# A new issue order for one step of a pipelined cross-attention and expert layer, with a transpose ring of four slots

## The chip, the cores and the metric

The kernel runs on one core of a Trainium2 chip. The metric is the device time of one execution in microseconds (us), here the median of three runs.

## The reference

32 samples, each with x of 256 tokens by 256 features and a context of 77 rows by 256. Everything is float32.

```
ln  = layernorm(layernorm(x)) * g_l + b_l          # 256 rows, the queries' side
xn  = layernorm(ctx) * g_x + b_x                   # 77 rows
q   = ln @ W_q;  k, v = split([xn; ln] @ W_kv)     # 333 keys, 4 heads of 64
sim = rmsnorm(q) * rmsnorm(k) / 8, masked over the context
x1  = x + softmax(sim) @ v @ W_out + b_out
h   = layernorm(x1)
w   = router(h)                                    # sigmoid scores, best group of 2, top 2 of 8 experts
out = x1 + sum_e w_e * relu(h @ up_e)^2 @ down_e + relu(h @ up_s)^2 @ down_s
```

Each expert has 128 inner features and the shared one has 512, so that there are twelve blocks of 128 features: four shared ones and eight experts.

## The kernel before

Every large product is made as three matmuls of reduced operands: each operand is split into a high part and a low part (the rest), and high by high, high by low and low by high are added up in PSUM (`split_product`, lines 261 to 263 of the profile). The high part is a copy on ScalarE (ACT) or VectorE (DVE), and the low part a subtraction on DVE or GpSimd (POOL).

The work is a software pipeline over the 32 samples, unrolled in full. Step b holds four things: the scores, the softmax and the product with v of sample b; the output projection and second layer norm of sample b; the whole expert layer of sample b-1 (`ffn(...)` on TensorE and ScalarE, `high` and `add` and `routing` on VectorE, `low` on GpSimd); and the first layer norm and q, k, v projections of sample b+1. Step 0 has no expert layer and step 31 no following sample. Each engine runs its own list, in an order written out by hand in its `step` function, and semaphores couple the lists. An engine runs its list strictly in order, so an operation that waits holds up everything behind it.

The pieces on TensorE (PE) that the change and the prediction name:

- `transpose_k`, `sum_q_squares`: the first pieces of a step (lines 321 and 309).
- `ffn("up", p)`: 12 matmuls of 256 columns into one of two banks; the first waits for both low parts of h, `x2_lo` (DVE, line 898). ScalarE takes the result twice (relu, square), VectorE makes `hid_hi` (line 981) and GpSimd `hid_lo` (line 1176).
- `ffn("shared", t)`: 12 matmuls that need `hid_hi` and `hid_lo` of the first two pairs. `ffn("down", e)`: 6 matmuls for one expert, which `add(e)` on VectorE weighs and adds (line 996).
- `score_pair`: the scores of two heads (lines 342 to 346); VectorE adds the mask and takes the row maximum, `mask_scores(b, u)` (line 830).
- `transpose_probs(b, u)`: three transposes (line 356) into a ring of three PSUM banks that the four score banks share. Transpose u of 0, 1 and 2 waits until VectorE has masked head 4 + u. ScalarE copies each to SBUF (`pt_out`, line 624), and `probs_times_v` takes them by pairs (line 370).
- `spread_inverse` (line 386) transposes the widened 1/sum, which ScalarE copies (`inv_t`); VectorE multiplies (`attn_out`, line 858), ScalarE takes the high part (`at_hi`, line 639), VectorE the low part (`attn_low`, line 864), and `project_out(b, t)` needs both.
- `project_kv(b+1, c)`: 6 matmuls of 512 columns for a third of the keys. The squares (ACT, line 594) of thirds 1 and 2 together are part 0 of `k_norms`, `k_scales` and `k_normalize`, and those of third 0 are part 1. `project_q` has 12 matmuls.
- `layer_norm2` on VectorE (lines 872 to 884) and `rstd_second` on GpSimd, then `normalize2` (line 891) make `x2_hat`, which `transpose_x2` (line 410) turns; then come `x2_high` on ScalarE and `x2_low` on VectorE.

In all steps but the last, the tail of VectorE's list is `layer_norm2`, `k_norms(0)`, `normalize2`, `k_norms(1)`, `k_normalize(0)`, `k_normalize(1)`, `q_low`, `x2_low`, `add(6)`, `q_norms`, `add(7)`; that of GpSimd is `rstd_second`, `k_scales(0)`, `k_scales(1)`. The transposed probabilities have eight slots in SBUF, laid over the buffer in which the up weights arrived.

Of the kernel before, what the change touches and what calls it, by code (L numbers as in the profile page):

```python
# [33 lines left out]
def build(nc, x, ctx_in, mask, g_x, b_x, g_l, b_l, q_gamma, k_gamma, w_q, w_kv, w_out, b_out,  # L34
# [3 lines left out]
    P = 128  # L38
# [5 lines left out]
    CH = 3  # L44
    KC = KEYS // CH
# [11 lines left out]
    with ExitStack() as stack:  # L57
# [60 lines left out]
        inv_wide = sb("inv_wide", [P, U, DH])  # L118
        PT_RING = 3
        SCORE_RING = 4  # L120
        PT_SB = 8
        probs_t = up_stage[0:KC, :, :].rearrange("p k n -> p (k n)").rearrange("p (r n) -> p r n", r=PT_SB)
        inv_t = sb("inv_t", [P, FT, S])
        attn = sb("attn", [P, FT, S])
        at_hi, at_lo = sb("at_hi", [P, FT, S], F32R), sb("at_lo", [P, FT, S], F32R)
# [131 lines left out]
        def _(pe):  # L257
# [91 lines left out]
            def transpose_probs(b, u):  # L349
                pe.wait_ge(prob_done, b * U + u + 1)  # L350
                if u < PT_RING:
                    pe.wait_ge(masked_done, b * U + SCORE_RING + u + 1)
                else:
                    pe.wait_ge(pt_done, b * U + u + 1 - PT_RING)
                for c in range(CH):
                    last = nc.tensor.transpose(attn_ps[0:KC, u % PT_RING, c * P:(c + 1) * P],  # L356
                                               probs[:, u, c * KC:(c + 1) * KC], ident[:])
                last.then_inc(pt_ps, 1)

            def probs_times_v(b, pair):  # L360
                t, ft = divmod(pair, FT)
                if pair == 0:
                    pe.wait_ge(masked_done, b * U + U)
                    pe.wait_ge(v_done, b * 2 + 2)
                pe.wait_ge(pt_done, b * U + 2 * pair + 2)
                cols = slice(ft * S + t * P, ft * S + (t + 1) * P)
                for c in range(CH):
                    for i in range(2):
                        h = 2 * ft + i
                        last = nc.tensor.matmul(attn_ps[i * DH:(i + 1) * DH, 3, cols],  # L370
                                                v_sb[:, c, h * DH:(h + 1) * DH],
                                                probs_t[:, (2 * pair + i) % PT_SB, c * P:(c + 1) * P],
                                                start=(c == 0), stop=(c == CH - 1))
                last.then_inc(pv_ps, 1)
# [100 lines left out]
            def step(b, experts, following):  # L475
                first = isinstance(b, int) and b == 0
                f, f_first = (b - 1, isinstance(b, int) and b == 1)

                def ffn(what, n):
                    if experts:  # L480
                        if what == "up":
                            up(f, n, f_first)
                        elif what == "shared":
                            down_shared(f, n, f_first)
                        else:
                            down_expert(f, n, f_first)

                transpose_k(b)
                sum_q_squares(b, first)
                ffn("up", 0)  # L490
                ffn("up", 1)
                if experts:
                    router(f)
                score_pair(b, 0, experts)
                ffn("up", 2)
                score_pair(b, 1, experts)
                ffn("up", 3)
                score_pair(b, 2, experts)
                ffn("shared", 0)
                ffn("shared", 1)  # L500
                score_pair(b, 3, experts)
                transpose_probs(b, 0)
                transpose_probs(b, 1)
                ffn("down", 0)
                transpose_probs(b, 2)
                transpose_probs(b, 3)
                ffn("up", 4)
                probs_times_v(b, 0)
                probs_times_v(b, 1)
                ffn("down", 1)  # L510
                transpose_probs(b, 4)
                transpose_probs(b, 5)
                ffn("down", 2)
                ffn("up", 5)
                transpose_probs(b, 6)
                ffn("down", 3)
                if following:
                    transpose_ln(b + 1, experts)
                transpose_probs(b, 7)
                ffn("down", 4)  # L520
                spread_inverse(b, following)
                probs_times_v(b, 2)
                probs_times_v(b, 3)
                if following:
                    project_kv(b + 1, 1)
                ffn("down", 5)
                project_out(b, 0, following)
                project_out(b, 1, following)
                if following:
                    project_kv(b + 1, 2)  # L530
                    project_kv(b + 1, 0)
                    project_q(b + 1)
                ffn("down", 6)
                transpose_x2(b)
                ffn("down", 7)


            pe.wait_ge(consts, 1)
# [25 lines left out]
        def _(act):  # L564
# [54 lines left out]

            def pt_out(b, u, first):  # L620
                act.wait_ge(pt_ps, b * U + u + 1)
                if not first:
                    act.wait_ge(pv_ps, b * PV + (u - PT_SB) // 2 + 1)
                nc.scalar.activation(probs_t[:, u % PT_SB, :], attn_ps[0:KC, u % PT_RING, 0:CH * P],  # L624
                                     ACT.Copy).then_inc(pt_done, 1)
# [38 lines left out]
            def step(b, experts, following):  # L664
                first = isinstance(b, int) and b == 0
                f, f_first = b - 1, isinstance(b, int) and b == 1
                ffn = (lambda p: hidden(f, p, f_first)) if experts else (lambda p: None)
                if first:

                    act.wait_ge(up_in, DMA)  # L670
                    split_hi(1, up_hi[:], up_stage[:])
                k_high(b, first)
                ffn(0)
                if first:
                    act.wait_ge(down_in, DMA)
                    split_hi(2, down_hi[:], down_stage[:])
                ffn(1)
                if experts:
                    router_exp(f, f_first)
                ffn(2)  # L680
                for u in range(4):
                    softmax(b, u, first)
                pt_out(b, 0, first)
                ffn(3)
                pt_out(b, 1, first)
                pt_out(b, 2, first)
                softmax(b, 4, first)
                pt_out(b, 3, first)
                softmax(b, 5, first)
                ffn(4)  # L690
                softmax(b, 6, first)
                pt_out(b, 4, first)
                softmax(b, 7, first)
                pt_out(b, 5, first)
                ffn(5)
                if following:
                    ln_full(b + 1, False)
                pt_out(b, 6, first)
                pt_out(b, 7, first)
                inverse_out(b, first)  # L700
                attn_high(b, 0, first)
                attn_high(b, 1, first)
                if following:
                    for part in range(2):
                        k_squares(b + 1, part, False)
                        v_out(b + 1, part, False)
                    q_out(b + 1, False)
                x2_high(b, first)
# [18 lines left out]
        def _(dve):  # L727
# [275 lines left out]
            def step(b, experts, following):  # L1003
# [65 lines left out]
                    ln_high(b + 1, False)  # L1069
                add(4)  # L1070
                attn_out(b, first)
                attn_low(b, 0)
                attn_low(b, 1)
                add(5)
                layer_norm2(b, first)
                if following:
                    k_norms(b + 1, 0, False)
                normalize2(b, first)
                if following:
                    k_norms(b + 1, 1, False)  # L1080
                if following:
                    k_normalize(b + 1, 0, False)
                    k_normalize(b + 1, 1, False)
# [47 lines left out]
        def _(pool):  # L1131
# [47 lines left out]
            def step(b, experts, following):  # L1179
                first = isinstance(b, int) and b == 0  # L1180

                def low(p):
                    if experts:
                        hidden_low(b - 1, p)

                q_scales(b, first)
                residual(b, first)
                for p in range(4):
                    low(p)
                if following:  # L1190
                    rstd_first(b + 1, False)
                low(4)
                low(5)
                if following:
                    ln_low(b + 1)
                rstd_second(b, first)
                if following:
                    k_scales(b + 1, 0, False)
                    k_scales(b + 1, 1, False)


# [65 lines left out]
```

## Time and profile before

| what | value |
|---|---|
| median of 3 runs | 1296.0 us (1295.01 to 1296.02) |
| the profiled execution, its own time | 1296.0 us |
| its span | 1294.1 us |
| mean granted TensorE clock | 0.989 |
| busy share of the span | PE 94%, DVE 81%, ACT 58%, POOL 42% |
| DMA | 19 GB/s of HBM traffic over the span |

How to read the rows below. A row of the timeline is the start in us, the time in us, the engine, the line, the operation, the tile written and the tiles read, the shapes, the count of merged instructions, and in square brackets the idle time before it with what released it. PEld is TensorE's weight load, which runs ahead of its matmul. Matmuls overlap: one of 256 columns is shown with 0.28 us and the next starts about 0.12 us after it, so the work of a piece is read from start to start. A row of the windows is the stretch, its length, busy time and count of instructions of PE, PEld, DVE, ACT and POOL, the granted TensorE clock as a share of full speed, the DMA share and GB/s. The steps between step 1 and step 30 repeat within some hundredths of a us; the step shown begins at 606.65 us.

### The profile page before, as it was taken

The page shows a single profiled execution, that of the slowest core. Times are in us where ns is not written, and L with a number is a line of the kernel's source. Part 1 is how long each engine was busy: PE and PEld are TensorE (multiplying, and loading weights), DVE is VectorE, ACT ScalarE, POOL GpSimd, SP SyncE. Part 2 cuts the span into 40 slices and gives each one's busy share as a digit, 9 for nine tenths or more (in the row PEclk, how much of TensorE's full clock was granted, in tenths as well). Part 3 has the DMA queues.
Part 4 walks back from the last instruction along what each step waited for, and adds up shares of the span by engine and source line. Part 5 has one row for each costly group of instructions (what it writes and reads, how often), then busy time and mean ns, then how long its engine had stood idle before and what let it go on. Part 6 is the DMA issues. An engine that isn't in the chain of part 4 may idle for free.

```text
span 1294.1 us, 29594 instructions
## 1 busy us (share of the span) xinstructions
PE 1218.2 (94%) x10176; PEld 1105.8 (85%) x10176; DVE 1048.6 (81%) x3561; ACT 752.5 (58%) x1733; POOL 539.6 (42%) x477
## 2 busy tenths in 40 slices
PE   3799999999999999999999999999999999999987
PEld 2589888889888888888888888888888888988876
DVE  3778888888888888888888888888888888888875
ACT  3566556666555666556656556656556566555652
POOL 3244454344344344444344444344444344344332
PEclk9799999999999999999999999999999999999998
DMA  4000000000000000000000000000000000000000
GB/s 145 12 12 21 20 20 10 12 21 20 21 20 16 5 21 20 20 20 20 2 21 20 20 20 20 2 21 20 20 20 20 2 21 21 20 20 20 2 9 17
DMA packets 28227, 25.84 MB, mean 20 GB/s; under 512 B 6640, under 2 KB 27536, under 8 KB 28080
## 3 DMA queue, kind: packets, MB, share of 16 engines
q1 hardware_dynamic: 27744, 23.83, 5.8%
q8 instruction: 82, 1.34, 0.4%
q0 software_dynamic: 336, 0.14, 0.2%
q14 instruction: 65, 0.53, 0.1%
HBM read 15.57 MB, written 8.39 MB: 19 GB/s over the span
## 4 chain that ended last, share of the span: by engine, by line
PE 60%; DVE 18%; issue 14%; ACT 7%; POOL 1%; DMA 1%; DVEq 0%; POOLq 0%; ACTq 0%
PE up_ps L261 8%; PE up_ps L263 7%; PE attn_ps L370 7%; PE up_ps L262 7%; PE attn_ps L356 4%; PE attn_ps L261 4%; PE down_ps L261 4%; DVE masked L830 4%; PE attn_ps L262 3%; PE attn_ps L263 3%; ACT relu L662 3%; PE down_ps L262 3%; PE down_ps L263 3%; ACT relu_sb L657 3%; DVE acc L996 2%
## 5 line engine op out<-in xcount | busy, mean ns | idle before, releaser
L1176 POOL TENSOR_TENSOR hid_lo<-relu,hid_hi 128x512 fp32r<-128x512 f32 x192 | 247.3, 1288 | 417.1 <-DVE hid_hi L981 417.1
L261 PE MATMUL down_ps<-down_hi,hid_hi 128*128 128x256 f32 x768 | 236.1, 307 | 5.1 <-issue 3.0
L996 DVE SCALAR_TENSOR_TENSOR acc<-down_ps,route_w,acc 128x256 f32<-128x256 f32 x512 | 221.6, 475 | 13.9 <-PE down_ps L263 13.5
L261 PE MATMUL up_ps<-x_hi,up_hi 128*128 128x256 f32 x768 | 227.7, 296 | 3.4 <-issue 0.4
L262 PE MATMUL down_ps<-down_lo,hid_hi 128*128 128x256 f32 x768 | 216.3, 282 | 0.0
L263 PE MATMUL down_ps<-down_hi,hid_lo 128*128 128x256 f32 x768 | 216.1, 281 | 0.0
L262 PE MATMUL up_ps<-x_lo,up_hi 128*128 128x256 f32 x768 | 216.1, 281 | 0.0
L263 PE MATMUL up_ps<-x_hi,up_lo 128*128 128x256 f32 x768 | 215.7, 281 | 0.0
L617 ACT ACTIVATE probs<-masked,neg_max,q_scale 128x333 f32<-128x333 f32 x256 | 168.3, 658 | 73.7 <-DVE neg_max L837 73.7
L657 ACT ACTIVATE relu_sb<-up_ps 128x512 f32<-128x512 f32 x192 | 114.6, 597 | 105.8 <-PE up_ps L263 99.2
L981 DVE CAST hid_hi<-relu 128x512 fp32r<-128x512 f32 x192 | 124.6, 649 | 56.6 <-ACT relu L662 56.4
L261 PEld LDWEIGHTS down_ps<-down_hi,hid_hi 128*128 128x128 f32 x768 | 145.7, 190 | 19.5 <-issue 17.6
L261 PEld LDWEIGHTS up_ps<-x_hi,up_hi 128*128 128x128 f32 x768 | 146.4, 191 | 18.1 <-issue 13.2
L262 PEld LDWEIGHTS down_ps<-down_lo,hid_hi 128*128 128x128 f32 x768 | 145.9, 190 | 1.2
L262 PEld LDWEIGHTS up_ps<-x_lo,up_hi 128*128 128x128 f32 x768 | 146.0, 190 | 0.0
L263 PEld LDWEIGHTS up_ps<-x_hi,up_lo 128*128 128x128 f32 x768 | 145.8, 190 | 0.0
L263 PEld LDWEIGHTS down_ps<-down_hi,hid_lo 128*128 128x128 f32 x768 | 145.4, 189 | 0.0
L624 ACT ACTIVATE up_stage<-attn_ps 111x384 f32<-111x384 f32 x256 | 117.8, 490 | 43.6 <-PE attn_ps L356 43.5
L1133 POOL TENSOR_TENSOR rstd<-var,minus_half 128x2 f32<-128x2 f32 (+1 forms) x64 | 51.4, 803 | 204.2 <-DVE var L884 191.7
L662 ACT ACTIVATE relu<-relu_sb 128x512 f32<-128x512 f32 x192 | 121.3, 632 | 6.1
L356 PE MATMUL attn_ps<-ident,probs 128*111 128x128 f32 x768 | 117.1, 283 | 7.9 <-DVE row_max L830 7.9
L830 DVE CUSTOM_DVE_ANT_0 masked<-attn_ps,mask_row 128x333 f32<-128x333 f32 x256 | 118.1, 498 | 0.3 <-issue 0.3
(147 smaller groups left out, 2821.5 us busy)
## 6 DMA issues: line engine op xcount, KB each, us to landing
x_in<-in_x SPq DMA_DIRECT2D x32, 256.0 KB, 2.8
out<-acc SPq DMA_DIRECT2D x32, 256.0 KB, 2.1
c_in<-in_ctx SPq DMA_DIRECT2D x32, 77.0 KB
up_stage<-in_up_t SPq DMA_DIRECT2D x1, 1536.0 KB, 12.9
down_stage<-in_down_t SPq DMA_DIRECT2D x1, 1536.0 KB, 15.3
mask_in<-in_mask SPq DMA_DIRECT2D x32, 9.6 KB, 2.6
w_stage<-in_w_kv SPq DMA_DIRECT2D x1, 512.0 KB, 5.8
w_stage<-in_w_q SPq DMA_DIRECT2D x1, 256.0 KB, 5.0
```

What stands on the lines that cost most here:

```text
L261: nc.tensor.matmul(out_ap, s_hi, m_hi, start=first, stop=False)
L262: nc.tensor.matmul(out_ap, s_hi, m_lo, start=False, stop=False)
L263: return nc.tensor.matmul(out_ap, s_lo, m_hi, start=False, stop=last)
L356: last = nc.tensor.transpose(attn_ps[0:KC, u % PT_RING, c * P:(c + 1) * P], probs[:, u, c * KC:(c + 1) * KC], ident[:])
L617: nc.scalar.activation(probs[:, u, :], masked[:, u, :], ACT.Exp, bias=neg_max[:, u:u + 1], scale=q_scale[:, u:u + 1], accum_out=row_sum[:, ...
L624: nc.scalar.activation(probs_t[:, u % PT_SB, :], attn_ps[0:KC, u % PT_RING, 0:CH * P], ACT.Copy).then_inc(pt_done, 1)
L657: nc.scalar.activation(relu_sb[:, p % 2, :], up_ps[:, p % 2, :], ACT.Relu).then_inc(relu_done, 1)
L662: nc.scalar.activation(relu2[:, p % 2, :], relu_sb[:, p % 2, :], ACT.Square).then_inc(relu2_done, 1)
L830: nc.vector.tensor_tensor_reduce(masked[:, u, :], attn_ps[:, u % SCORE_RING, 0:KEYS], mask_row[:], 1.0, -MASKED, ALU.add, ALU.max, row_max ...
L981: nc.vector.tensor_copy(hid_hi[:, p % HID_RING, :], relu2[:, p % 2, :]).then_inc(hid_hi_done, 1)
L996: nc.vector.scalar_tensor_tensor(acc[:, t, :], down_ps[:, (e + 1) % 2, t * D:(t + 1) * D], route_w[:, t, e:e + 1], acc[:, t, :], ALU.mult, ...
L1176: nc.gpsimd.tensor_tensor(hid_lo[:, p % HID_RING, :], relu2[:, p % 2, :], hid_hi[:, p % HID_RING, :], ALU.subtract).then_inc(hid_lo_done, 1)
```

## The change

The probabilities' ring goes from eight slots to four and gets a buffer of its own, with the waits that four slots need. The lists of all four computing engines are reordered within the step: on TensorE the shared products and `up(3)` change places around the scores, transposes are spread singly between expert pieces, `down(5)` comes ahead of `spread_inverse`, third 2 of the keys ahead of the second output projection, and `down(7)` ahead of `transpose_x2`.

```diff
-        PT_SB = 8
-        probs_t = up_stage[0:KC, :, :].rearrange("p k n -> p (k n)").rearrange("p (r n) -> p r n", r=PT_SB)
+        PT_SB = 4
+        probs_t = sb("probs_t", [KC, PT_SB, CH * P])
...
                 score_pair(b, 1, experts)
-                ffn("up", 3)
+                ffn("shared", 0)
                 score_pair(b, 2, experts)
-                ffn("shared", 0)
                 ffn("shared", 1)
                 score_pair(b, 3, experts)
                 transpose_probs(b, 0)
+                ffn("up", 3)
                 transpose_probs(b, 1)
                 ffn("down", 0)
                 transpose_probs(b, 2)
-                transpose_probs(b, 3)
                 ffn("up", 4)
                 probs_times_v(b, 0)
-                probs_times_v(b, 1)
+                transpose_probs(b, 3)
                 ffn("down", 1)
                 transpose_probs(b, 4)
+                ffn("down", 2)
+                probs_times_v(b, 1)
                 transpose_probs(b, 5)
-                ffn("down", 2)
                 ffn("up", 5)
+                ffn("down", 3)
+                if following:
+                    transpose_ln(b + 1, experts)
+                probs_times_v(b, 2)
                 transpose_probs(b, 6)
-                ffn("down", 3)
-                if following:
-                    transpose_ln(b + 1, experts)
+                ffn("down", 4)
                 transpose_probs(b, 7)
-                ffn("down", 4)
+                ffn("down", 5)
                 spread_inverse(b, following)
-                probs_times_v(b, 2)
                 probs_times_v(b, 3)
                 if following:
                     project_kv(b + 1, 1)
-                ffn("down", 5)
                 project_out(b, 0, following)
+                if following:
+                    project_kv(b + 1, 2)
                 project_out(b, 1, following)
                 if following:
-                    project_kv(b + 1, 2)
                     project_kv(b + 1, 0)
                     project_q(b + 1)
                 ffn("down", 6)
+                ffn("down", 7)
                 transpose_x2(b)
-                ffn("down", 7)
...
             def pt_out(b, u, first):
                 act.wait_ge(pt_ps, b * U + u + 1)
-                if not first:
+                if not first or u >= PT_SB:
                     act.wait_ge(pv_ps, b * PV + (u - PT_SB) // 2 + 1)
...
                 pt_out(b, 1, first)
+                softmax(b, 4, first)
                 pt_out(b, 2, first)
-                softmax(b, 4, first)
-                pt_out(b, 3, first)
                 softmax(b, 5, first)
                 ffn(4)
+                pt_out(b, 3, first)
                 softmax(b, 6, first)
...
                 attn_out(b, first)
+                add(5)
                 attn_low(b, 0)
                 attn_low(b, 1)
-                add(5)
+                if following:
+                    k_norms(b + 1, 0, False)
                 layer_norm2(b, first)
                 if following:
-                    k_norms(b + 1, 0, False)
+                    k_norms(b + 1, 1, False)
                 normalize2(b, first)
-                if following:
-                    k_norms(b + 1, 1, False)
...
                 low(5)
                 if following:
                     ln_low(b + 1)
+                    k_scales(b + 1, 0, False)
                 rstd_second(b, first)
                 if following:
-                    k_scales(b + 1, 0, False)
                     k_scales(b + 1, 1, False)
```

## Rows read from the trace of the kernel before

**Rows 1.** The page: the span.

```profile
span 1294.1 us, 29594 instructions
```

**Rows 2.** Busy time by windows: one whole step, and a stretch of step 1.

```profile
606.65:645.34 38.69, 37.70 (x321) 34.27 (x320) 32.49 (x112) 23.25 (x54) 16.66 (x14) 1.00 0.05 17
...
66.00:68.00 2.00, 2.00 (x10) 2.00 (x11) 0.70 (x2) 0.00 (x0) 2.00 (x2) 0.50 0.00 0
```

**Rows 3.** The waits: TensorE's longest, us in total, times, longest.

```profile
PE up_ps L386 <- DVE inv_wide L850: 20.3, 31, 1.2
```

**Rows 4.** Timeline of TensorE, first half of the step.

```profile
608.29 0.36 PE L261 MATMUL up_ps<-x_hi,up_hi 128*128 128x256 f32 x1
...
611.10 0.17 PE L421 MATMUL attn_ps<-gate_parts,x_hi 128*128 128x16 f32 x1
...
614.92 0.38 PE L261 MATMUL up_ps<-x_hi,up_hi 128*128 128x256 f32 x1
...
616.52 0.42 PE L342 MATMUL attn_ps<-k_hi,q_hi 64*128 64x334 f32 x2
...
620.86 0.91 PE L356 MATMUL attn_ps<-ident,probs 128*111 128x128 f32 x6
```

**Rows 5.** Timeline of the weight loads: the step's two waits.

```profile
622.72 0.60 PEld L356 LDWEIGHTS attn_ps<-ident,probs 128*111 128x111 f32 x5 [0.43 <-issue]
...
633.51 0.42 PEld L386 LDWEIGHTS up_ps<-ident,inv_wide 128*128 128x128 f32 x4 [0.84 <-DVE inv_wide L850]
```

**Rows 6.** Timelines of GpSimd and VectorE: what the shared products and transposes wait for.

```profile
614.02 1.29 POOL L1176 TENSOR_TENSOR hid_lo<-relu,hid_hi 128x512 fp32r<-128x512 f32 x1 [0.36 <-DVE hid_hi L981]
...
619.91 0.49 DVE L830 CUSTOM_DVE_ANT_0 masked<-attn_ps,mask_row 128x333 f32<-128x333 f32 x1
...
622.09 0.50 DVE L830 CUSTOM_DVE_ANT_0 masked<-attn_ps,mask_row 128x333 f32<-128x333 f32 x1
```

**Rows 7.** Timeline of TensorE, second half: third 1, output projection, third 2, next step.

```profile
635.66 0.46 PE L261 MATMUL attn_ps<-w_hi,ln_hi 128*111 128x512 f32 x1
...
637.84 0.28 PE L261 MATMUL up_ps<-w_hi,at_hi 128*128 128x256 f32 x1
...
639.25 0.40 PE L261 MATMUL attn_ps<-w_hi,ln_hi 128*111 128x512 f32 x1
...
645.34 0.76 PE L321 MATMUL attn_ps<-ident,k_rms 111*128 111x111 f32 x6
```

**Rows 8.** Timeline, all engines: from attention output to projection, this step and the last.

```profile
636.91 0.76 DVE L864 TENSOR_TENSOR at_lo<-attn,at_hi 128x256 fp32r<-128x256 f32 x2 [0.48 <-ACT at_hi L639]
...
638.04 0.88 DVE L996 SCALAR_TENSOR_TENSOR acc<-down_ps,route_w,acc 128x256 f32<-128x256 f32 x2 [0.36 <-PE down_ps L263]
...
1253.17 1.53 PE L370 MATMUL attn_ps<-up_stage,v_sb 111*64 111x128 f32 x24
...
1256.55 0.36 PE L261 MATMUL up_ps<-w_hi,at_hi 128*128 128x256 f32 x1 [0.94 <-DVE at_lo L864]
```

**Rows 9.** Timeline of VectorE and GpSimd: the tails of two steps.

```profile
606.85 0.68 DVE L780 TENSOR_TENSOR q_lo<-up_ps,q_hi 128x512 fp32r<-128x512 f32 x1
...
607.77 0.41 DVE L898 TENSOR_TENSOR x_lo<-up_ps,x_hi 128x256 fp32r<-128x256 f32 x1
...
639.45 0.69 DVE L872 TENSOR_TENSOR x<-up_ps,x_res 128x512 f32<-128x512 f32 x1 [0.54 <-PE up_ps L263]
...
641.25 0.17 DVE L884 TENSOR_SCALAR var<-mv 128x2 f32<-128x2 f32 x1
641.48 0.69 DVE L795 TENSOR_REDUCE k_sum<-k_sq 111x8 f32<-111x512 f32 x1
...
642.29 0.74 DVE L891 TENSOR_SCALAR x_hat<-x,mv,rstd 128x256 f32<-128x256 f32 x2
...
642.45 2.71 POOL L1133 TENSOR_TENSOR k_scale<-k_norm,minus_half 111x8 f32<-111x8 f32 x2 [0.25 <-DVE k_norm L800]
...
644.23 0.69 DVE L810 TENSOR_TENSOR k_rms<-attn_ps,k_scale 111x512 f32<-111x512 f32 x1 [0.67 <-POOL k_scale L1133]
```

More of the change, by code:

```diff
@@ L505, in step @@
                 transpose_probs(b, 2)
-                transpose_probs(b, 3)
                 ffn("up", 4)
                 probs_times_v(b, 0)
-                probs_times_v(b, 1)
+                transpose_probs(b, 3)
                 ffn("down", 1)
                 transpose_probs(b, 4)
+                ffn("down", 2)
+                probs_times_v(b, 1)
                 transpose_probs(b, 5)
-                ffn("down", 2)
                 ffn("up", 5)
-                transpose_probs(b, 6)
                 ffn("down", 3)
@@ L518, in step @@
                     transpose_ln(b + 1, experts)
+                probs_times_v(b, 2)
+                transpose_probs(b, 6)
+                ffn("down", 4)
                 transpose_probs(b, 7)
-                ffn("down", 4)
+                ffn("down", 5)
                 spread_inverse(b, following)
-                probs_times_v(b, 2)
                 probs_times_v(b, 3)
```

## The prediction, on record before the changed kernel was run

> **What bounds the kernel now.** I read the page first: the span [rows 1]. Then the windows, for one step [rows 2]: TensorE is busy for 37.70 of 38.69 us at the full granted clock (1.00, 2.4 GHz). So most of a step is TensorE's own work, and an order can win only its waits. Then the waits: the longest is that for the widened inverse, 20.3 us over 31 steps [rows 3]. Last the timelines of every engine through one step, because a sum of busy time doesn't say how far a piece can move. In the weight loads two waits stand out, 0.43 us at `transpose_probs(2)` and 0.84 us at `spread_inverse` [rows 5]. A third hides in the seam of two steps: `up(0)` starts at 608.29 [rows 4], and the second half of `x2_low` ends at 607.77 + 0.41 = 608.18 [rows 9]. After a change of operands 0.11 us from VectorE's end to the matmul is what a released wait looks like, so VectorE sets the start of `up(0)`; in PE's own pace it would come about 0.28 earlier. All three together are 1.55 us a step: that is what any order could win, some 47 us over 30 steps.
>
> So two loops are close together: TensorE's work, and a loop on VectorE that runs from `x2_low` through `add(6)`, `high(0)`, `high(1)` and the router to the masked scores. The change leaves VectorE's list from `x2_low` to `mask_scores(7)` as it was. So I lay the new step out from `up(0)`, with the durations of the old one.
>
> **First stretch, `up(0)` to the first probabilities' transpose.** Before, `transpose_probs(0)` starts 620.86 - 608.29 = 12.57 us after `up(0)` [rows 4]. It needs head 4 masked; that ends at 619.91 + 0.49 [rows 6]. For head 6 the mask ends at 622.09 + 0.50 = 622.59 [rows 6] and the weight load follows at 622.72 [rows 5], so a wait costs 0.13 to 0.17 more. Thus the transpose can't start before 620.57, or 12.28 after `up(0)`, whatever TensorE has left out ahead of it. In the new order TensorE is there earlier: `up(3)`, 616.52 - 614.92 = 1.60 us with its change of kind [rows 4], has gone behind the transpose. It gains 0.29 us and must idle for the rest. A part of that idling shows already at `ffn("shared", 0)`, which now stands where `up(3)` stood, at 614.92, and needs `hid_lo(1)`, which ends at 614.02 + 1.29 = 615.31 [rows 6]: a wait of about 0.5. The other 0.6 us stands at `transpose_probs(0)`. This piece is **-0.29**. Were the mask out of the way, TensorE would arrive at 619.9, which bounds the gain at 0.9.
>
> **Second stretch, to the end of `project_kv(1)`.** Everything from `transpose_probs(0)` to `project_out(0)` took 637.84 - 620.86 = 16.98 us [rows 4, 7], of which 1.27 are the two waits [rows 5]. Both go: when `transpose_probs(2)` comes 3.2 us after the first transpose, head 6 has been masked; and `spread_inverse` comes behind `down(5)`, a transpose and a `probs_times_v` more, at about 14.6 us after the first transpose, while the inverse, which waits for `high(5)` and `add(3)` on VectorE, is there at about 13.8. `up(3)` is added with 1.60, and one more change between transposes and split products with about 0.1 (12 matmuls at 2.81/24 = 0.117 are 1.40, against 1.60 with a change on each side [rows 4]). 16.98 - 1.27 + 1.60 + 0.1 is 17.4: **+0.42**. The moved transposes, the four slots and ScalarE's order I cost at nothing: the cover is TensorE's own list. `pt_out(3)`, now behind `ffn(4)`, ends about 0.9 us before `probs_times_v(1)`; `pt_out(4)` starts some 1.2 us after `probs_times_v(0)` has freed its slot; both halves of `transpose_ln` pass, the second by about 0.1. If one of these misses it costs tenths of a us a step.
>
> **Third, the wait at `project_out(0)`.** The last step before shows this chain bare: `probs_times_v` ends at 1253.17 + 1.53 = 1254.70, and the projection starts at 1256.55, after a wait for `at_lo` [rows 8]. That is 1.85 us. `add(5)` now stands between `attn_out` and `attn_low`. It takes 0.88, but `attn_low` waited 0.48 for ScalarE's high part there anyway [rows 8], so it adds about 0.25: 2.1 us. Before, two pieces covered this: third 1 and `down(5)`, 637.84 - 635.66 = 2.18 [rows 7]. Now only third 1 does, 2.18 less six matmuls, 1.46. TensorE waits **+0.6** (at least 0.4 without `add(5)`'s share).
>
> **Fourth, the tail.** Time from `project_out(0)`: before, to the next `up(0)`, 645.34 - 637.84 = 7.50 to `transpose_k` [rows 7] and 1.64 on, 9.14. In the new order third 2 ends 2.1 us after the start, the second half of the projection at 2.8, third 0 at 4.2, `project_q` at 5.65, `down(6)` and `down(7)` at 7.1. On VectorE, `k_norms(0)` is now ahead of `layer_norm2`. ScalarE's squares are ready at 2.9, the reduction of 0.69 [rows 9] and its small follower end at 3.84, and the residual add, which could start at 3.0, starts at 3.76. From there to the start of `x2_hat` is 642.29 - 639.45 = 2.84, and 0.74 to its end [rows 9]: 7.35. GpSimd is not in the way: the first `k_scales` (1.7 of the 2.71 [rows 9]) runs from 3.9 to 5.7, and the variance, 1.80 behind the add, comes then. `transpose_x2` waits until 7.45 (0.35 late). `k_normalize(0)`, 0.69 [rows 9], ends at 7.97, so `transpose_k` starts at 8.07 (0.25 late again). Then `k_normalize(1)` 8.3, `q_low` to 8.9, and from the start of `q_low` to the end of `x2_low` 608.18 - 606.85 = 1.33 [rows 9]: 9.56. `up(0)` starts at 9.67, again released by VectorE. This is 9.67 - 9.14 = **+0.53**. Before, `down(7)` behind `transpose_x2` covered this; that cover is gone.
>
> **The sum.** -0.29 + 0.42 + 0.6 + 0.53 is 1.26 us a step, 39.95 against 38.69. Thirty steps (1 to 30) give 37.8; step 0 has the tail alone (+0.3: its other waits are longer than the moves), the last step the `add(5)` share and a little more (+0.4). The span goes from 1294.1 to 1332.6; the profiled execution has 1.9 us around it and is itself the median of 1296.0, so 1334.
>
> **Rivals.**
> (a) Faster, chance 7%. TensorE's list in the new order without any wait in the tail and at the projection is 39.95 - 0.6 - 0.8 = 38.5, for the first stretch stays with the mask: 0.15 less than before, 1291. It needs the low part of the attention output 0.6 us earlier and `x2_hat` and the normalized keys 0.4 to 0.6 earlier than the rows give. For it speaks that the first `k_scales` leaves the chain at the seam; against it, that `k_norms(0)` delays `layer_norm2` by as much as it frees. Between 38.6 and 38.8 lies no change, 5%.
> (b) Half of it, 22%: my waits at the projection and the tail are too long by half, because the small operations overlap more than where they stood. 0.6 to 0.7 less a step: 1305 to 1322.
> (c) The forecast, 55%, 1323 to 1346.
> (d) The four slots or `transpose_ln` hold ScalarE or TensorE by 0.3 us or more, 6%: 1347 to 1360.
> (e) The clock, 5%. The new step idles in six places, about 2.4 us in all. In step 1, after step 0's waits, ten matmuls took 2.00 us at a granted clock of 0.50 [rows 2], 1.2 GHz, where the full clock takes 0.117 each [rows 4]. One such stretch each step would cost at least 1.0 us: 1364 and more. Against it: waits of 0.43 and 0.84 in a step left 1.00. The Trainium skill (TensorE: Matmul & The Clock Gate, "HAM oscillation — how this bites in real kernels") describes a kernel in which the waits of every round let the clock fall each time.
>
> The range leaves out (a) and (e), most of no change, and the ends of (b) and (d): 1308 to 1348. About 0.2%, 2.6 us, is what a measurement of this kernel can tell from no change: faster by more 0.07, within 0.05, slower 0.88.
>
> **What would show it.** In the profile after: a step of about 40 us; the wait for the widened inverse gone, and that for head 6; in their place waits of TensorE for `hid_lo` (0.5) at the shared product, for the mask (0.6) at the first transpose, for `at_lo` (0.6) at the projection, for `x2_hat` (0.35), and for `k_rms` (0.25). `transpose_probs(0)` should stand 12.3 us after `up(0)`, `project_out(0)` 18.0 after that, and the next `up(0)` 9.7 after that. I am wrong if `at_lo` is ready when third 1 ends, or if `up(0)` comes less than 9.2 us after the projection.

## The result: 3.2% slower, and the profile after

The changed kernel takes 1336.9 us, median of four runs (1335.6 to 1338.2), against 1295.6 before in the same series: ratio 1.032, 95% interval 1.0305 to 1.0335. That is 41.3 us more. The prediction was 1334, 38 more. In experiments 5 and 11 one run of four took 2348.9 and 2688.1 us, for a cause that stays open, and is left out of the ratios and medians below.

The page, the windows for one whole step (from `up(0)` to the next `up(0)`; columns as in [rows 2]) and the waits of TensorE:

```profile
span 1335.5 us, 29598 instructions
...
587.89:627.93 40.04, 38.48 (x318) 34.15 (x319) 31.98 (x112) 23.46 (x55) 16.57 (x14) 1.00 0.05 17
```

```profile
PE attn_ps L356 <- ACT probs L618: 17.1, 30, 0.6
PE up_ps L261 <- DVE at_lo L865: 16.5, 31, 2.1
...
PE down_ps L261 <- issue: 12.5, 31, 0.9
```

A step takes 40.04 us against 38.69 [rows 2], at the same granted clock of 1.00; read over five steps it is 40.06 against 38.68 (single steps are 0.25 to 0.35 longer in both kernels). 30 steps by 1.38 are 41 us, the whole difference. VectorE, ScalarE and GpSimd do as much per step as before within 0.6 us. TensorE's busy time rises by 0.78 us, from 37.70 [rows 2] to 38.48, though its matmuls are the same: a row of 256 columns is shown with 0.28 us where the next one can start 0.12 after it, so a part of each wait is counted as busy. The wait for the widened inverse [rows 3] is gone and three others, in 30 or 31 steps each, are there.

TensorE's timeline through the step:

```profile
587.89 0.36 PE L261 MATMUL up_ps<-x_hi,up_hi 128*128 128x256 f32 x1
...
600.16 0.55 PE L356 MATMUL attn_ps<-ident,probs 128*111 128x128 f32 x3 [0.57 <-ACT probs L618]
...
602.21 0.36 PE L261 MATMUL down_ps<-down_hi,hid_hi 128*128 128x256 f32 x1
...
603.00 0.49 PE L356 MATMUL attn_ps<-ident,probs 128*111 128x128 f32 x3
...
615.38 0.88 PE L370 MATMUL attn_ps<-probs_t,v_sb 111*64 111x128 f32 x12
616.19 0.48 PE L261 MATMUL attn_ps<-w_hi,ln_hi 128*111 128x512 f32 x1
...
618.32 0.35 PE L261 MATMUL up_ps<-w_hi,at_hi 128*128 128x256 f32 x1 [0.49 <-DVE at_lo L865]
...
627.93 0.36 PE L261 MATMUL up_ps<-x_hi,up_hi 128*128 128x256 f32 x1
```

| stretch | before, us | forecast, us | after, us |
|---|---|---|---|
| `up(0)` to `transpose_probs(0)` | 12.57 | 12.28 | 12.27 |
| on to `project_out(0)` | 16.98 | 18.0 | 18.16 |
| on to the next `up(0)` | 9.14 | 9.67 | 9.61 |
| step | 38.69 | 39.95 | 40.04 |

The weight loads of that step that idled longest, and the two ahead of `transpose_x2` and `transpose_k`; against the two of [rows 5]:

```profile
594.98 0.19 PEld L261 LDWEIGHTS down_ps<-down_hi,hid_hi 128*128 128x128 f32 x1 [0.63 <-issue]
...
600.13 0.38 PEld L356 LDWEIGHTS attn_ps<-ident,probs 128*111 128x111 f32 x3 [0.82 <-ACT probs L618]
...
618.28 0.19 PEld L261 LDWEIGHTS up_ps<-w_hi,at_hi 128*128 128x128 f32 x1 [0.91 <-issue]
...
625.69 0.20 PEld L410 LDWEIGHTS attn_ps<-ident,x_hat 128*128 128x128 f32 x2 [0.27 <-DVE x_hat L892]
...
626.29 0.58 PEld L321 LDWEIGHTS attn_ps<-ident,k_rms 111*128 111x128 f32 x6 [0.18 <-DVE k_rms L811]
```

All five places were forecast; the sixth, `up(0)`, is read below. What ended the waits is read on the other engines' timelines (GpSimd and then VectorE in the first stretch, then VectorE at the projection and in the tail):

```profile
593.62 1.28 POOL L1177 TENSOR_TENSOR hid_lo<-relu,hid_hi 128x512 fp32r<-128x512 f32 x1 [0.36 <-DVE hid_hi L982]
...
599.51 0.49 DVE L831 CUSTOM_DVE_ANT_0 masked<-attn_ps,mask_row 128x333 f32<-128x333 f32 x1
...
616.97 0.87 DVE L997 SCALAR_TENSOR_TENSOR acc<-down_ps,route_w,acc 128x256 f32<-128x256 f32 x2
617.76 0.75 DVE L865 TENSOR_TENSOR at_lo<-attn,at_hi 128x256 fp32r<-128x256 f32 x2
...
627.41 0.42 DVE L899 TENSOR_TENSOR x_lo<-up_ps,x_hi 128x256 fp32r<-128x256 f32 x1
```

`hid_lo(1)` ends at 594.90 and the shared product's weights load at 594.98. The mask of head 4 ends at 600.00 and the transpose's load starts at 600.13. The name behind that wait, ScalarE's exponential, is not the cause: the kernel makes this transpose wait for the exponential of head 0 and for the mask of head 4. The first was over at 598.09, and the one that happened to end near the wait belongs to head 3. The last low part of h ends at 627.83 and `up(0)` starts at 627.93, 0.10 later, as before (0.11).

### The profile page after: what moved, and what is told of

It is laid out like the page before. It is cut to its first block, busy times and chain, and to the rows that moved or that the text cites. A ratio compares the mean times of both kernels' runs of the same rounds, so it can differ in the third digit from the quotient of the medians.

```text
span 1335.5 us, 29598 instructions
## 1 busy us (share of the span) xinstructions
PE 1243.6 (93%) x10176; PEld 1102.9 (83%) x10176; DVE 1036.1 (78%) x3561; ACT 759.3 (57%) x1733; POOL 536.4 (40%) x477
## 4 chain that ended last, share of the span: by engine, by line
PE 40%; issue 25%; DVE 13%; ACT 12%; POOL 9%; DMA 1%; DVEq 0%; ACTq 0%; POOLq 0%
PE up_ps L261 6%; PE attn_ps L356 6%; PE up_ps L263 6%; PE up_ps L262 6%; ACT probs L618 5%; PE attn_ps L370 4%; POOL k_scale L1134 4%; ACT relu L663 3%; ACT relu_sb L658 3%; DVE masked L831 3%; POOL ln_lo L1145 3%; DVE acc L997 2%; PE attn_ps L309 2%; PE down_ps L261 2%; PE down_ps L262 2%
## 5 line engine op out<-in xcount | busy, mean ns | idle before, releaser
L1134 POOL TENSOR_TENSOR k_scale<-k_norm,minus_half 111x8 f32<-111x8 f32 x64 | 84.6, 1322 | 200.5 <-DVE k_norm L801 200.5
L625 ACT ACTIVATE probs_t<-attn_ps 111x384 f32<-111x384 f32 x256 | 123.8, 485 | 57.2 <-PE attn_ps L356 57.2
L356 PE MATMUL attn_ps<-ident,probs 128*111 128x128 f32 x768 | 137.5, 290 | 17.9 <-ACT probs L618 17.1
L356 PEld LDWEIGHTS attn_ps<-ident,probs 128*111 128x111 f32 x768 | 101.4, 177 | 42.7 <-ACT probs L618 36.6
```

Source lines behind the costliest of these rows:

```text
L1134: nc.gpsimd.tensor_tensor(dst, src, minus_half[0:src.shape[0], 0:src.shape[1]], ALU.pow).then_inc(done, 1)
```

## The experiments

Each ratio is to the kernel before on the same chip, with its 95% interval. The intervals are about 0.0015 to each side, so the difference of two ratios is known to about 0.002, some 3 us; the step times tell smaller differences. The step is read from the trace over five steps or more, from one `sum_q_squares` to another. Single undos start from the changed kernel (1.0320, 40.06 us).

| kernel | ratio | interval | us, median | step, us |
|---|---|---|---|---|
| before | 1 | | 1295.6 | 38.68 |
| changed | 1.0320 | 1.0305 to 1.0335 | 1336.9 | 40.06 |
| 1, ring of eight | 1.0321 | 1.0306 to 1.0337 | 1337.7 | 40.07 |
| 2, down(5) and add(5) back | 1.0279 | 1.0263 to 1.0294 | 1332.2 | 39.93 |
| 3, front back | 1.0261 | 1.0246 to 1.0276 | 1329.8 | 39.84 |
| 4, pairs back | 1.0244 | 1.0227 to 1.0261 | 1328.0 | 39.71 |
| 5, tail back | 1.0238 | 1.0221 to 1.0255 | 1326.0 | 39.69 |
| 6, transpose_x2 ahead of down(7) | 1.0325 | 1.0310 to 1.0341 | 1338.1 | 40.10 |
| 7, before with the new front | 1.0124 | 1.0107 to 1.0141 | 1312.0 | 39.23 |
| 8, add(5) back | 1.0261 | 1.0246 to 1.0276 | 1330.0 | 39.87 |
| 9, only the middle new | 1.0149 | 1.0134 to 1.0164 | 1314.3 | 39.31 |
| 10, before, inverse covered | 0.9858 | 0.9843 to 0.9873 | 1276.3 | 38.11 |
| 11, and the mask covered | 0.9802 | 0.9783 to 0.9822 | 1268.4 | 37.84 |
| 12, front and pairs back | 1.0131 | 1.0112 to 1.0151 | 1310.7 | 39.17 |

**1. The ring of eight.**

```diff
-        PT_SB = 4
-        probs_t = sb("probs_t", [KC, PT_SB, CH * P])
+        PT_SB = 8
+        probs_t = up_stage[0:KC, :, :].rearrange("p k n -> p (k n)").rearrange("p (r n) -> p r n", r=PT_SB)
...
-                if not first or u >= PT_SB:
+                if not first:
```

> The changed kernel with the ring of eight slots over the up weights' buffer, all four lists in the new order. Theory of the covers (the order of TensorE's list has taken the work away that hid waits on other engines): nothing changes, 1337 within 2 us, since ScalarE copied into the ring of four 1.2 us after the slot came free. Rival, the ring of four holds ScalarE and through it TensorE: a good part of the 41 us comes back, 1325 or less.

1.0321: no difference from the changed kernel. The four slots and the new buffer cost nothing.

**2. down(5) back as a cover of the projection.**

```diff
-                ffn("down", 5)
                 spread_inverse(b, following)
...
                     project_kv(b + 1, 1)
+                ffn("down", 5)
                 project_out(b, 0, following)
...
-                add(5)
                 attn_low(b, 0)
                 attn_low(b, 1)
+                add(5)
```

> The changed kernel with down(5) back between the third 1 of the keys and the projection, and add(5) back behind the two low parts (both together, since add(5) waits for down(5) and would hold the low parts). Theory of the covers: the projection no longer waits for the low part (0.6 us a step), the widened inverse is just ready when spread_inverse comes; 0.6 to 0.75 us a step, 1314 to 1319. Rival, the wait only moves to spread_inverse as in the kernel before (0.8 us): no gain or 5 us more, 1337 to 1342.

5 us in place of 18 to 23. The projection no longer waits, but the wait went to two other places, neither of them the one the rival named. Weight loads and GpSimd in one step of this kernel:

```profile
612.18 1.76 POOL L1145 TENSOR_TENSOR ln_lo<-ln_t,ln_hi 128x333 fp32r<-128x333 f32 x2 [0.47 <-DVE ln_hi L776]
...
612.82 0.64 PEld L370 LDWEIGHTS attn_ps<-probs_t,v_sb 111*64 111x64 f32 x12 [0.38 <-ACT probs_t L625]
...
614.01 0.17 PEld L261 LDWEIGHTS attn_ps<-w_hi,ln_hi 128*111 128x111 f32 x1 [0.56 <-issue]
```

Third 1 of the keys needs `ln_lo`, which ends at 613.94, and the last product with v waits for the eighth copy. `down(5)` in its new place had covered these two. My expectation had looked only at the inverse and the low part of the attention output.

**3. The front back.**

```diff
                 score_pair(b, 1, experts)
+                ffn("up", 3)
+                score_pair(b, 2, experts)
                 ffn("shared", 0)
-                score_pair(b, 2, experts)
                 ffn("shared", 1)
                 score_pair(b, 3, experts)
                 transpose_probs(b, 0)
-                ffn("up", 3)
                 transpose_probs(b, 1)
```

> The changed kernel with TensorE's list from score_pair(1) to transpose_probs(1) as before (up(3) ahead of the scores, both shared products together, transposes 0 and 1 together). Theory of the covers: the waits for hid_lo (0.6) and for the mask of head 4 (0.8) go, the wait for the mask of head 6 (0.4) comes back; transposing head 2 falls 14.5 us after up(0) as before in place of 15.1; 0.65 us a step, 1317. Rival, the lone transposes and lone products are what costs (changes between kinds of matmuls): only one of the lone transposes goes, 0.1 us a step, 1334.

8 us (0.22 us a step), between theory (0.65) and rival (0.1). `transpose_probs(2)` did come 14.46 us after `up(0)`, as said. The rest was lost further on, in GpSimd's and the weight loads' timelines:

```profile
601.24 1.29 POOL L1177 TENSOR_TENSOR hid_lo<-relu,hid_hi 128x512 fp32r<-128x512 f32 x1 [6.15 <-DVE hid_hi L982]
...
602.60 0.19 PEld L261 LDWEIGHTS down_ps<-down_hi,hid_hi 128*128 128x128 f32 x1 [0.32 <-issue]
```

`down(2)` now waits for `hid_lo(3)`, which ends at 602.53. VectorE's list sets that time in every one of these kernels: `hid_lo(3)` ends 18.8 us after `up(0)` (here at 583.75), so that `down(2)` can't start before 18.9. The new middle has put `down(2)` ahead of `probs_times_v(1)` and `transpose_probs(5)`; in the changed kernel the late front hides that. Whether this is right is tested by 9 and 12.

**4. Pairs back.**

```diff
                 transpose_probs(b, 2)
+                transpose_probs(b, 3)
                 ffn("up", 4)
                 probs_times_v(b, 0)
-                transpose_probs(b, 3)
+                probs_times_v(b, 1)
                 ffn("down", 1)
                 transpose_probs(b, 4)
+                transpose_probs(b, 5)
                 ffn("down", 2)
-                probs_times_v(b, 1)
-                transpose_probs(b, 5)
                 ffn("up", 5)
...
+                pt_out(b, 3, first)
                 softmax(b, 5, first)
                 ffn(4)
-                pt_out(b, 3, first)
                 softmax(b, 6, first)
```

> The changed kernel with transposes 2 and 3, 4 and 5 and the first two products with v side by side again, on TensorE and for pt_out(3) on ScalarE; the front, down(5) and the tail stay new. Theory of the covers: about 0.1 us a step for fewer changes of kind, 1334. Rival, the lone pieces are the cost: in the profile after, a lone product with v takes 0.81 us and half of a pair 0.73, so 0.3 us a step or more, 1328 or less.

10 us, 0.35 a step: the rival was right here. No wait of TensorE went, so these are the lone pieces themselves. From the transpose of head 2 to `up(5)` the changed kernel takes 6.03 us (603.00 to 609.03) and this one 5.76 (638.03 to 643.79), with the same pieces in between. In the changed kernel the product of one pair takes 0.81 us, start to start (604.84 to 605.64), and the weight load of what follows a lone product idles for 0.17 us. Two products side by side have that idle load once. The lone transposes that follow an expert piece, as at 603.00, show none. First three rows of the changed kernel, then two of this one:

```profile
604.84 0.88 PE L370 MATMUL attn_ps<-probs_t,v_sb 111*64 111x128 f32 x12
605.64 0.58 PE L356 MATMUL attn_ps<-ident,probs 128*111 128x128 f32 x3
...
609.03 0.37 PE L261 MATMUL up_ps<-x_hi,up_hi 128*128 128x256 f32 x1
```

```profile
638.03 0.82 PE L356 MATMUL attn_ps<-ident,probs 128*111 128x128 f32 x6
...
643.79 0.29 PE L261 MATMUL up_ps<-x_hi,up_hi 128*128 128x256 f32 x1
```

The weight loads of the changed kernel behind lone products:

```profile
605.64 0.38 PEld L356 LDWEIGHTS attn_ps<-ident,probs 128*111 128x111 f32 x3 [0.17 <-ACT probs L618]
...
608.70 0.38 PEld L356 LDWEIGHTS attn_ps<-ident,probs 128*111 128x111 f32 x3 [0.17 <-ACT probs L618]
...
612.69 0.38 PEld L356 LDWEIGHTS attn_ps<-ident,probs 128*111 128x111 f32 x3 [0.17 <-issue]
```

**5. The tail back.**

```diff
                 project_out(b, 0, following)
-                if following:
-                    project_kv(b + 1, 2)
                 project_out(b, 1, following)
                 if following:
+                    project_kv(b + 1, 2)
                     project_kv(b + 1, 0)
...
-                ffn("down", 7)
                 transpose_x2(b)
+                ffn("down", 7)
...
-                if following:
-                    k_norms(b + 1, 0, False)
                 layer_norm2(b, first)
                 if following:
-                    k_norms(b + 1, 1, False)
+                    k_norms(b + 1, 0, False)
                 normalize2(b, first)
+                if following:
+                    k_norms(b + 1, 1, False)
...
-                    k_scales(b + 1, 0, False)
                 rstd_second(b, first)
                 if following:
+                    k_scales(b + 1, 0, False)
```

> The changed kernel with the whole tail as before: both halves of the output projection side by side, then thirds 2 and 0, transpose_x2 ahead of down(7), k_norms(0) behind layer_norm2 and the first k_scales behind rstd_second. Theory of the covers: from project_out(0) to the next up(0) 9.14 us in place of 9.61, so 0.45 us a step, 1323. Rival, the tail's moves balance each other (the key norms leave the chain by as much as they delay the second layer norm): 1337.

10.6 us by the ratios, 0.37 a step, against 0.45: the theory's side.

**6. transpose_x2 alone.**

```diff
-                ffn("down", 7)
                 transpose_x2(b)
+                ffn("down", 7)
```

> The changed kernel with transpose_x2 ahead of down(7) again, and nothing else. The prediction said that down(7) behind transpose_x2 had covered the low part of h and that this cover is gone; then it should come back: 0.5 us a step, 1322. Against it stands the layout of the step: x2_hat sets the transpose and VectorE's list the low part, wherever down(7) stands; then nothing changes, 1337 to 1339. I take the second for likelier.

1.0325: no change. The second reading is right, and my prediction's remark on the cover of `down(7)` was wrong.

**7. The new front alone, on the kernel before.** The edit is that of experiment 3, the other way round.

> The kernel before with the front alone as changed (shared products apart ahead of the scores, up(3) between transposes 0 and 1). Theory of the covers: transposing head 2 comes 15.1 us after up(0) in place of 14.5, and all that follows with it, because the wait at spread_inverse is for up(5) and moves along: 0.65 us a step, 1316. Rival, that wait of 0.84 us takes the delay up: 1296.

16 us, 0.55 a step (0.65 forecast). The wait for the inverse is still there at its full size (0.63 us on the matmuls; before, 20.3 us over 31 steps [rows 3], 0.65 each), so nothing absorbed the delay:

```profile
600.24 0.66 PE L386 MATMUL up_ps<-ident,inv_wide 128*128 128x128 f32 x4 [0.63 <-DVE inv_wide L850]
```

**8. add(5) alone.**

```diff
-                add(5)
                 attn_low(b, 0)
                 attn_low(b, 1)
+                add(5)
```

> The changed kernel with add(5) behind the two low parts again. Theory of the covers: the low part comes 0.2 to 0.25 us earlier, and the projection waits so much less: 1330. Rival, ScalarE's high part sets the time and add(5) fills a gap of VectorE: 1337.

1330.0, 0.19 us a step: the theory's number. It is no less than experiment 2 gained with this and another edit (0.13 a step), so `down(5)` behind third 1 is by itself no gain in the changed kernel.

**9. Only the middle new.** The edits of experiments 2, 3 and 5 together.

> The changed kernel with the front, the place of down(5) and add(5), and the tail as before. What is left new is the middle: the ring of four, transposes and products with v spread singly, and one product with v ahead of spread_inverse. Theory of the covers plus a cost of lone pieces: 38.69 us a step less the wait at spread_inverse (0.84), plus about 0.4 at third 1, which then waits for ln_lo, plus 0.3 for lone pieces: 38.55, so 1292; 1285 to 1300. Rival, something in the middle itself costs most of the 41 us: 1315 or more.

1314.3, just short of the rival's 1315 and far from the theory's 1292. The step has waits of 0.38 and 0.57 at the last product and at third 1, as in 2, and `down(2)` again starts 18.9 us after `up(0)` (here at 617.47), behind `hid_lo(3)`:

```profile
634.95 1.28 POOL L1176 TENSOR_TENSOR hid_lo<-relu,hid_hi 128x512 fp32r<-128x512 f32 x1 [6.14 <-DVE hid_hi L981]
...
636.30 0.19 PEld L261 LDWEIGHTS down_ps<-down_hi,hid_hi 128*128 128x128 f32 x1 [0.26 <-issue]
...
645.41 0.17 PEld L261 LDWEIGHTS attn_ps<-w_hi,ln_hi 128*111 128x111 f32 x1 [0.57 <-issue]
```

In the kernel before, `down(2)` came 19.5 after `up(0)` without a wait, and 10.0 us before the projection; here, with a product and a lone transpose moved behind it, 11.3 before. My expectation had left out this wait, although experiment 3 had shown it.

**10 and 11. Two orders that cover the waits.** On the kernel before:

```diff
                 ffn("down", 4)
-                spread_inverse(b, following)
                 probs_times_v(b, 2)
+                spread_inverse(b, following)
                 probs_times_v(b, 3)
+                ffn("down", 5)
                 if following:
                     project_kv(b + 1, 1)
-                ffn("down", 5)
```

> The kernel before with probs_times_v(2) ahead of spread_inverse, and down(5) ahead of third 1 in place of behind it. Theory of the covers: the first covers the wait for the inverse (0.84), the second covers that for ln_lo, which would come next, and the projection keeps both pieces as cover for its low part (2.18 against 1.85): 0.7 us a step, 1274. Rival, as in experiment 2 the wait moves on to third 1 or the last product with v: 1290 to 1296.

And with it:

```diff
                 ffn("down", 0)
+                ffn("up", 4)
                 transpose_probs(b, 2)
                 transpose_probs(b, 3)
-                ffn("up", 4)
+                ffn("down", 1)
                 probs_times_v(b, 0)
                 probs_times_v(b, 1)
-                ffn("down", 1)
...
-                pt_out(b, 2, first)
                 softmax(b, 4, first)
+                pt_out(b, 2, first)
                 pt_out(b, 3, first)
```

> The same, and up(4) ahead of transposes 2 and 3, down(1) ahead of the first products with v, and on ScalarE softmax 4 ahead of pt_out(2). Theory of the covers: up(4) covers the wait for the mask of head 6 (0.4), and one change of kind goes: 0.4 to 0.5 us a step below the kernel without it, 1260. Rival, down(2) then comes before its hid_lo, which VectorE's list fixes at 18.9 us after up(0): the gain is cut to 0.2 us a step, 1268.

0.9858 and 0.9802: 18 and 26 us faster than the kernel before. The first came near its forecast (1276.3 against 1274). The second is the best kernel of this study, 1268.4 us. In its step no weight load idles more than 0.24 us (before: 0.43 and 0.84 [rows 5]):

```profile
607.38 0.71 PEld L356 LDWEIGHTS attn_ps<-ident,probs 128*111 128x111 f32 x6 [0.21 <-issue]
...
619.85 0.42 PEld L386 LDWEIGHTS up_ps<-ident,inv_wide 128*128 128x128 f32 x4 [0.24 <-DVE inv_wide L850]
...
620.44 0.63 PEld L370 LDWEIGHTS attn_ps<-up_stage,v_sb 111*64 111x64 f32 x12 [0.17 <-ACT up_stage L624]
```

The gain over 10, 0.27 a step, lies between theory and rival, but not for the rival's reason: `down(2)` starts at 613.85, after its `hid_lo(3)` (612.28 + 1.28 = 613.56). That is 0.44 us earlier in the step than in 10 (19.05 after `up(0)` against 19.49), the whole wait for the mask. The next piece gives part of it back:

```profile
615.43 0.87 DVE L996 SCALAR_TENSOR_TENSOR acc<-down_ps,route_w,acc 128x256 f32<-128x256 f32 x2
...
616.42 0.19 PEld L261 LDWEIGHTS down_ps<-down_hi,hid_hi 128*128 128x128 f32 x1
```

`down(3)` writes the bank that `add(1)` on VectorE reads, and its weight load starts 0.12 us after `add(1)` ends (616.30). The transpose ahead of it takes 0.42 us, start to start, against 0.25 in 10, though no idle time is shown. Another 0.07 goes to `spread_inverse`, whose load idles 0.24 for the inverse (0.17 in 10). These are again times of VectorE's list.

**12. Front and pairs together.**

> The changed kernel with the edits of experiments 3 and 4 together: the front as before, and transposes and first products with v in pairs as before; down(5), add(5) and the tail stay new. In experiments 3 and 9 down(2) waited for hid_lo(3), which VectorE's list gives 18.9 us after up(0); in the changed kernel down(2) stands too early in its list but comes late because the front is late, so that undoing the front alone gains 7 us. Theory: two covers are lost that overlap; with both undone down(2) falls 19.5 us after up(0) and waits no more, and the front gives its full 0.65 us a step beside the 0.3 of the pairs: 1308 (1304 to 1312). Rival, the two simply add up as measured one by one (7 and 9 us): 1321.

1.0131. Against the changed kernel that is 0.0189, 24.5 us, where the two alone gave 8 and 10. The theory said 28, the rival 16. The trace has the mask's wait of the kernel before and no wait at `down(2)`, whose weight load stands at 635.71, after `hid_lo(3)` (633.71 + 1.28 = 634.99). The row at 634.36 is `down(1)`:

```profile
630.64 0.71 PEld L356 LDWEIGHTS attn_ps<-ident,probs 128*111 128x111 f32 x6 [0.42 <-issue]
634.36 0.19 PEld L261 LDWEIGHTS down_ps<-down_hi,hid_hi 128*128 128x128 f32 x1 [0.17 <-issue]
...
635.71 0.19 PEld L261 LDWEIGHTS down_ps<-down_hi,hid_hi 128*128 128x128 f32 x1
```

## Why the prediction was right, and where it was not

**The first stretch** held to 0.01 us. VectorE's list from `x2_low` to the mask of head 4 is the same in both kernels, and so the first transpose can't come before 12.27. Moving `up(3)` behind it takes 1.4 us of work away from a stretch in which TensorE has to wait anyway and puts it where TensorE is the bound. Experiment 7 gives the new front alone, with what it does further on: 16 us on the kernel before. Taking it back in the changed kernel gives 8 (experiment 3), so it has no single share of the 41.

**The second stretch** came out 0.15 too short. Its end, third 1's, is near the forecast (616.19 + 1.44 = 617.63, 17.47 after the first transpose against 17.4), but two terms in it were mis-sized against each other. "The moved transposes, the four slots and ScalarE's order I cost at nothing", with 0.1 for one more change of kind, is the step that failed: the lone pieces cost 0.35 us a step (experiment 4), about a quarter of the loss. The other way round, `up(3)` was entered with 1.60 and that 0.1, because the rows gave its time between score matmuls. In the kernel before, transposes 0 and 1 together take 0.67 us, from 620.86 [rows 4] to

```profile
621.53 0.36 PE L261 MATMUL down_ps<-down_hi,hid_hi 128*128 128x256 f32 x1
```

and with `up(3)` between them they take 2.05 (600.16 to 602.21). So `up(3)` adds 1.38 and not 1.70. One error of 0.35 too little and one of 0.32 too much: that the stretch came out close is luck in this part. The four slots do cost nothing (experiment 1).

**The wait at the projection** was given as 0.6 and is 0.69 (617.63 to 618.32). That the chain from the product with v takes 1.85 without `add(5)` and 2.1 with it stands: 615.38 + 0.88 to 618.32 is 2.06, and `add(5)` alone measured 0.19 us a step (0.25 forecast).

**The tail** took 9.61 (9.67 forecast), by the mechanism given: `x2_hat`, then `k_normalize`, `q_low` and `x2_low` set the next `up(0)`. Undoing it gave 0.37 a step, not the 0.53 of the sum. The remark that `down(7)` behind `transpose_x2` had been the cover was wrong (experiment 6): wherever it stands, VectorE's list decides. The edit that matters in the tail is another, and the trace leaves two:

```profile
621.21 0.39 PE L261 MATMUL attn_ps<-w_hi,ln_hi 128*111 128x512 f32 x1
...
622.12 0.69 DVE L873 TENSOR_TENSOR x<-up_ps,x_res 128x512 f32<-128x512 f32 x1
...
624.90 0.74 DVE L892 TENSOR_SCALAR x_hat<-x,mv,rstd 128x256 f32<-128x256 f32 x2 [0.29 <-POOL rstd L1134]
```

`x2_hat` starts 6.58 us after `project_out(0)` (618.32), before 4.45 [rows 7, 9]. With third 2 between its halves the projection is through after 2.89 us and not 1.41 [rows 7], which is 1.48 of these 2.13; the rest, about 0.7, is `k_norms(0)` ahead of the residual add. What each of the two costs alone was not run.

**The terms don't add as single undos.** 5, 8, 10 and 11 us come back for four undos (experiments 2 to 5), 34 in sum and not 41. The forecast summed stretches of one fixed order, and came to 39.95 us a step against 40.04. But each wait has another right behind it, and `hid_lo(3)`, which the prediction did not name, binds `down(2)` as soon as the front is early. Experiment 12 shows it: two undos together give more than both alone.

**The rivals.** No wait was absorbed (a), and the waits at the projection and in the tail were not half as long (b): 0.69 us against 0.6, and a tail of 9.61 against 9.67. The ring did not hold ScalarE (d, experiment 1). The clock stayed at 1.00 in the step and 0.988 in the mean (0.989 before), though the five weight loads above idle for 2.8 us in sum (e).

## What to carry to other kernels

When engines run fixed lists, find the times that one engine's list fixes (here VectorE's mask and `hid_hi`), and keep the bound engine's independent work ahead of the first operation that needs them; behind it the work costs its full length (`up(3)`: 1.38 us, of which the first stretch gave back 0.30). A wait that an order removes is worth only the distance to the next one: before moving a piece, list every operand of what then comes earlier, with the time at which it is ready (experiments 10 and 11 moved a cover and the next cover together and gained 1.4% and 2.0%). Undoing single parts of a reorder says little of their worth.

## What the runs showed of the hardware

Small pieces of another kind are not free on TensorE though nothing waits. A product of 12 matmuls with a transpose behind it takes 0.81 us where half of 24 takes 0.73 (632.90 to 634.36 for 24 in the trace of experiment 12, the second of these the weight load of `down(1)` in its rows above). The weight load behind a product with v idles 0.17 us, whatever follows: a transpose (605.64), an expert piece (634.36 in experiment 12). Spreading transposes and products singly cost 0.35 us a step of 40.

A wait need not show as idle time. In experiment 11 `down(3)` waited for VectorE's `add(1)`, and its rows show no idle time; only the start-to-start time of the piece ahead of it grew, from 0.25 to 0.42 us.
